# Router scores of the last layer as 64 more columns of the bottleneck product

**Profiler page.** How to read it: one execution, slowest core, us unless ns; L and a number is a source line. 1 busy time by engine, 2 the same in 40 slices (tenths; PEclk the granted TensorE clock), 3 DMA queues, 4 the chain that set the end, 5 groups by cost and what they waited for, 6 DMA issues and landing times.

```text
span 421.3 us, 6169 instructions; the slowest of 8 cores (420.4 to 421.3 us)
## 1 busy us (share of the span) xinstructions
PE 414.5 (98%) x2203; PEld 218.0 (52%) x2203; DVE 354.0 (84%) x781; ACT 272.5 (65%) x541; POOL 1.3 (0%) x10
## 2 busy tenths in 40 slices
PE   8999999999999999999999999999999999999996
PEld 3444444454455545555545555555555555556664
DVE  1779986982589999799995989999989999999764
ACT  2749664233256654666645868999989898899230
POOL 1000000000000000000000000000000000000000
PEclk9999999999999999999999999999999999999999
DMA  7899998471836777586772341274546575664001
GB/s 131 267 302 266 262 251 242 107 174 50 186 84 171 193 188 193 89 188 188 170 178 33 100 101 51 66 177 109 142 116 134 154 203 143 167 174 120 2 1 50
DMA packets 18782, 62.36 MB, mean 148 GB/s; under 512 B 2368, under 2 KB 2752, under 8 KB 18752
## 3 DMA queue, kind: packets, MB, share of 16 engines
q1 hardware_dynamic: 18752, 61.98, 57.3%
HBM read 61.45 MB, written 0.52 MB: 147 GB/s over the span
## 4 chain that ended last, share of the span: by engine, by line
PE 95%; DMA 2%; DVE 1%; ACT 0%; issue 0%; SPq 0%; DVEq 0%
PE psum L1096 49%; PE psum L1051 14%; PE psum L1173 10%; PE psum L1202 9%; PE psum L1188 7%; PE psum L1107 2%; DMA v_mem<-in_ctx_t 2%; PE psum L1215 1%; PE psum L1127 1%; PE psum L1065 1%; PE psum L1303 0%; PE psum L1296 0%; DVE h L961 0%; DVE c_mem L834 0%; PE psum L1327 0%
## 5 line engine op out<-in xcount | busy, mean ns | idle before, releaser
L1096 PE MATMUL psum<-w_mem,c_mem 128*128 128x512 f16 x768 | 169.7, 379 | 1.0 <-DVE w_mem L839 0.6
L1096 PEld LDWEIGHTS psum<-w_mem,c_mem 128*128 128x128 f16 x768 | 75.0, 98 | 88.7 <-DVE w_mem L839 1.1
L653 DVE SCALAR_TENSOR_TENSOR w_mem<-stage,w_mem 128x1024 f16<-128x1024 f32 x84 | 100.3, 1219 | 1.1 <-ACT w_mem L477 0.2
L480 ACT ACTIVATE w_mem<-stage 128x1024 f16<-128x1024 f32 x80 | 82.1, 1069 | 2.0 <-DMA stage<-in_wblk 1.1
L527 ACT ACTIVATE junk<-psum 128x128 bf16<-128x128 f32 x96 | 25.4, 281 | 51.2 <-PE psum L1096 51.2
L1173 PE MATMUL psum<-k_mem,q_mem 128*128 128x512 f16 x192 | 46.7, 379 | 0.0
L1051 PE MATMUL psum<-w_mem,h_mem 128*128 128x512 f16 x192 | 44.1, 379 | 0.0
L616 ACT ACTIVATE c_mem<-psum 128x512 f16<-128x512 f32 x64 | 34.8, 598 | 13.2 <-PE psum L1188 13.1
L1096 PE MATMUL psum<-w_mem,ht 128*128 128x512 f16 x192 | 42.9, 379 | 0.0
L859 DVE CUSTOM_DVE_ANT_0 w_mem<-psum,maskt 128x1024 f32<-128x1024 f32 x32 | 38.9, 1217 | 3.6 <-issue 3.3
L922 DVE TENSOR_TENSOR c_mem<-psum,c_mem 128x512 f16<-128x512 f32 x64 | 41.1, 684 | 0.4 <-ACT c_mem L616 0.4
(11 more groups left out here) (164 smaller groups left out, 396.9 us busy)
## 6 DMA issues: line engine op xcount, KB each, us to landing
stage<-in_wblk SPq DMA_DIRECT2D x92, 512.0 KB, 5.4
k_mem<-in_ctx_kn SPq DMA_DIRECT2D x8, 512.0 KB, 7.3
v_mem<-in_ctx_t SPq DMA_DIRECT2D x5, 512.0 KB, 6.7
stage<-in_wblk SPq DMA_DIRECT2D x8, 256.0 KB, 8.8
v_mem<-in_ctx_t SPq DMA_DIRECT2D x6, 256.0 KB, 8.7
stage<-in_wra SPq DMA_DIRECT2D x1, 544.0 KB, 8.5
xa<-in_x SPq DMA_DIRECT2D x1, 512.0 KB, 6.9
stage<-in_lora_b SPq DMA_DIRECT2D x1, 512.0 KB, 8.3
```

Of the source, the lines that this page charges most:

```text
L480: nc.scalar.activation(parts(q, 0), staged(q), ACT.Copy, scale=WSC).then_inc(w_hi, 1)
L653: nc.vector.scalar_tensor_tensor(parts(q, 1), staged(q), WSC, parts(q, 0), ALU.mult, ALU.subtract)\
L1096: ins = nc.tensor.matmul(bank[u % UNIT_BANKS], left, w[r][:, k, :], start=(k == 0 and (l, r) == PASSES[0]), stop=(k == KC - 1 and (l, r) = ...
```

**Starting point.**

| what | value |
|---|---|
| timed executions | 422.76, 489.1 and 503.22 us |
| profiled execution | 423.09 us |
| span of its slowest core | 421.3 us (all cores 420.4 to 421.3) |
| TensorE matmuls busy | 414.5 us, 98% |
| VectorE busy | 354.0 us, 84% |
| ScalarE busy | 272.5 us, 65% |
| GpSimd busy | 1.3 us, 10 instructions |
| granted TensorE clock | 0.998 to 1.000 of full speed on every core |
| chain that ended last | TensorE 95%, DMA 2%, VectorE 1% |

**Reference program.**

```python
def _L1_ffn_ref(x, A_w, B_w, Wq_w, keys):        # x: layernorm of the residual, 1024 wide
    ...
    q = jnp.einsum('bsd,rd->bsr', x, Wq_w)       # ROUTER_DIM = 16
    scores = jnp.einsum('bsr,er->bse', q, keys)  # NUM_EXPERTS = 64
    top_vals, top_idx = jax.lax.top_k(scores, TOP_K)      # TOP_K = 16
    top_w = jax.nn.softmax(top_vals, axis=-1)
    gate = jnp.sum(jax.nn.one_hot(top_idx, NUM_EXPERTS, dtype=top_w.dtype) * top_w[..., None], axis=-2)
    z = jnp.einsum('bsd,nd->bsn', x, A_w)        # 64 experts x rank 8 = 512
    z = z.reshape(*z.shape[:-1], NUM_EXPERTS, RANK)
    z_gated = (z * gate[..., None]).reshape(*z.shape[:-2], BOTTLENECK)
    out = jnp.einsum('bsn,on->bso', z_gated, B_w) * SCALING
    return out
```

**Modification.** GpSimd multiplies the router's query weight and the keys into one 1,024 x 64 matrix, `mix`: 16 products and 15 sums of 128 x 512 float32 elements, between the projections. To do this it uses the memory of the mask for the products and `h` for the keys, which are now loaded to all 128 partitions (4 KB on each). The weight and keys are loaded earlier, the mask later and only after the last sum. GpSimd then splits `mix` into two float16 parts in front of the columns of A, which stand 576 apart now instead of 512. TensorE's query product and the product with the keys go away, and the first half of `z` has 320 columns instead of 256. VectorE and ScalarE read the scores from PSUM; there is one more small VectorE instruction, which takes the weight's scale out. The second half of `z` is finished before the gated first half is turned.

```diff
+        wa_s = [k_mem[:, 2 * l * BLK:2 * l * BLK + KC * WIDE].rearrange("p (k n) -> p k n", k=KC) for l in range(2)]
...
+        z_half = [z_bank[0][:, NX:NX + BOT // 2], z_bank[1][:, BOT // 2:BOT]]
+        sco = z_bank[0][:, 0:NX]
...
-                    if q == FIRST["K1"]:
+                    if q == FIRST["Q2"] + 1:
+                        sp.dma_start(wq[:, :], wqr).then_inc(router_in, 16)
+                        sp.wait_ge(h_turned, 4)
+                        sp.dma_start(h[:, :], keys_t.rearrange("r e -> (r e)").unsqueeze(0).broadcast_to([P, RD * NX]))\
+                            .then_inc(router_in, 16)
+                    if q == FIRST["Q6"]:
+                        sp.wait_ge(mix_summed, RD)
                         sp.dma_start(maskt[:, :], mask).then_inc(mask_in, 16)
-                        sp.dma_start(wq[:, :], wqr).then_inc(router_in, 16)
-                        sp.dma_start(keys[:, :], keys_t).then_inc(router_in, 16)
...
+                pool.wait_ge(router_in, 32)
+                nc.gpsimd.tensor_scalar(wq[:, :], wq[:, :], WSC, None, ALU.mult).then_inc(mix_scaled, 1)
+                pool.wait_ge(mix_scaled, 1)
+                mix_s, prod_s = (m[:, :].rearrange("p (k n) -> p k n", k=KC) for m in (mix, maskt[:, 0:KC * NX]))
+                for r in range(RD):
+                    row = h[:, r * NX:(r + 1) * NX].unsqueeze(1).broadcast_to([P, KC, NX])
+                    factors = wq[:, :].rearrange("p (k r) -> p k r", k=KC)[:, :, r:r + 1].broadcast_to([P, KC, NX])
+                    if r:
+                        pool.wait_ge(mix_summed, r)
+                    nc.gpsimd.tensor_tensor(prod_s if r else mix_s, row, factors, ALU.mult).then_inc(mix_made, 1)
+                    pool.wait_ge(mix_made, r + 1)
+                    if r == 0:
+                        pool.sem_inc(mix_summed, 1)
+                    else:
+                        nc.gpsimd.tensor_tensor(mix_s, mix_s, prod_s, ALU.add).then_inc(mix_summed, 1)
+                pool.wait_ge(mix_summed, RD)
+                pool.wait_ge(scored, TILES // 2)
+                nc.gpsimd.tensor_copy(wa_s[0][:, :, 0:NX], mix_s).then_inc(mix_split, 1)
+                pool.wait_ge(mix_split, 1)
+                nc.gpsimd.tensor_tensor(wa_s[1][:, :, 0:NX], mix_s, wa_s[0][:, :, 0:NX], ALU.subtract).then_inc(mix_split, 1)
...
+                    if (item, c) == (A_ITEM, PIECES - 1):
+                        act.wait_ge(scored, 5 * HG)
...
-                act.wait_ge(rq_done, 1)
-                nc.scalar.activation(rq[:, :], rq_bank[0:RD, 0:P], ACT.Copy, scale=IWSC).then_inc(rq_copied, 1)
                 act.wait_ge(exp2_ask, 1)
-                nc.scalar.activation(ex2, sco, ACT.Exp, scale=st[:, 19:20], bias=sc2[:, 0:1]).then_inc(exp2_done, 1)
+                nc.scalar.activation(ex2, sco, ACT.Exp, scale=st[:, 16:17], bias=sc2[:, 0:1]).then_inc(exp2_done, 1)
...
+                dve.wait_ge(mix_split, 2)
...
-                dve.wait_ge(sc_done, 1)
-                link.mark(nc.vector.tensor_copy(sco, rq_bank[:, 256:256 + NX]))
                 root_scale()
-                chain_wait()
+                dve.wait_ge(z_done, 1)
+                dve.sem_inc(gate, 1)
                 link.mark(nc.vector.max(m16[:, 0, :], sco))
                 root_step()
-                chain_wait()
-                link.mark(nc.vector.match_replace(rep2a, m16[:, 0, :], sco, -BIG))
                 root.wait()
                 root_square()
                 chain_wait()
+                link.mark(nc.vector.match_replace(rep2a, m16[:, 0, :], sco, -BIG))
+                root_scale()
+                chain_wait()
                 link.mark(nc.vector.max(m16[:, 1, :], rep2a))
-                root_scale()
                 root_step()
                 root.wait()
-                nc.vector.tensor_scalar(sc2[:, 0:1], m16[:, 0, 0:1], -1.0, gain, ALU.mult, ALU.mult).then_inc(exp2_ask, 1)
+                root(nc.vector.tensor_scalar(gain_w, gain, IWSC, None, ALU.mult))
+                nc.vector.tensor_scalar(sc2[:, 0:1], m16[:, 0, 0:1], -1.0, gain_w, ALU.mult, ALU.mult).then_inc(exp2_ask, 1)
...
-                pe.wait_ge(wq_lo, 1)
-                wq_v = [x[:, :].rearrange("p (k n) -> p k n", k=KC) for x in wq_s]
-                wa, wb = blocks("A", KC), blocks("B", BC)
-
-                def rq_pass(l, r, chunks):
+                wb = blocks("B", BC)
+
+                def z_pass(half, l, r, chunks=range(KC)):
+
+                    first = half * (NX + BOT // 2)
+                    dst = z_half[1] if half else z_bank[0][:, 0:NX + BOT // 2]
                     for k in chunks:
-                        ins = nc.tensor.matmul(rq_bank[0:RD, 0:P], wq_v[l][:, k, :], ht[r][:, k, :],
-                                               start=(k == 0 and (l, r) == (0, 0)), stop=(k == KC - 1 and (l, r) == (0, 1)))
-                    return ins
-
-                def z_pass(half, l, r, chunks=range(KC)):
-                    cols = slice(half * BOT // 2, (half + 1) * BOT // 2)
-                    for k in chunks:
-                        ins = nc.tensor.matmul(z_bank[half][:, cols], ht[l][:, k, :], wa[r][:, k, cols],
+                        ins = nc.tensor.matmul(dst, ht[l][:, k, :], wa_s[r][:, k, first:(WIDE if half else NX + BOT // 2)],
                                                start=(k == 0 and (l, r) == (0, 0)), stop=(k == KC - 1 and (l, r) == (1, 0)))
                     return ins
 
 
                 split_wait(pe, "A")
+                pe.wait_ge(mix_split, 2)
                 for c in range(2):
                     pe.wait_ge(h_hi, 5 + c)
-                    for l in range(2):
-                        rq_pass(l, 0, range(4 * c, 4 * c + 4))
-                    z_pass(0, 0, 0, range(4 * c, 4 * c + 4))
+                    for r in range(2):
+                        z_pass(0, 0, r, range(4 * c, 4 * c + 4))
                 for c in range(2):
                     pe.wait_ge(h_lo, 5 + c)
-                    ins = rq_pass(0, 1, range(4 * c, 4 * c + 4))
-                ins.then_inc(rq_done, 1)
-                z_pass(0, 0, 1, range(3 * KC // 4))
-                pe.wait_ge(rq_copied, 1)
-                nc.tensor.matmul(rq_bank[:, 256:256 + NX], rq[:, :], keys[:, :], start=True, stop=True).then_inc(sc_done, 1)
-                z_pass(0, 0, 1, range(3 * KC // 4, KC))
-                z_pass(0, 1, 0).then_inc(z_done, 1)
+                    ins = z_pass(0, 1, 0, range(4 * c, 4 * c + 4))
+                ins.then_inc(z_done, 1)
 
                 def turn_z(half):
                     pe.wait_ge(zg_done, half + 1)
 
                 z_pass(1, 0, 0)
                 z_pass(1, 0, 1)
+                z_pass(1, 1, 0).then_inc(z_done, 1)
                 turn_z(0)
-                z_pass(1, 1, 0).then_inc(z_done, 1)
                 split_wait(pe, "B")
                 y_half(0, 0)
                 turn_z(1)
```

More of the change, by code:

```diff
@@ L103 @@
             SPLIT_WITH[t] += (SPLITS.index(BESIDE_O[t]),)
+WIDE = NX + W512
 FIRST_O_END = SPLITS.index((FIRST_O, PIECES - 1))
@@ L119 @@
 LATE_TURNED = {1: len(NORMED) - 4, 4: len(NORMED) - 3, 8: len(NORMED) - 2, 9: len(NORMED) - 1}
-ROUTER_WITH = 3 * HG + 1
 ONE_TURN = 18
@@ L232, in build @@
         wq = sb("wq", [P, KC * RD], F32)
-        wq_s = [sb(f"wq_s{l}", [P, KC * RD], F16) for l in range(2)]
-        keys = sb("keys", [RD, NX], F32)
-        rq = sb("rq", [RD, P], F32)
+        mix = sb("mix", [P, KC * NX], F32)
         m16 = sb("m16", [P, 2, 8], F32)
@@ L240, in build @@
         sq_sum = sb("sq_sum", [P, 2], F32)
-        sco, rep2a, rep2b, ex2, gt = (c_mem[:, 4 * BOT + 2 * NX * i:4 * BOT + 2 * NX * (i + 1)].bitcast(F32)
-                                      for i in range(5))
+        rep2a, rep2b, ex2, gt = (c_mem[:, 4 * BOT + 2 * NX * i:4 * BOT + 2 * NX * (i + 1)].bitcast(F32)
+                                      for i in range(4))
         zg = c_mem[:, 0:2 * BOT].bitcast(F32)
@@ L267, in normed_bank @@
             return bank[7] if m >= ONE_TURN else bank[3 + m % 2]
-        h4_bank, rq_bank, z_bank, zt_bank, y_bank = [bank[0], bank[1]], bank[6], [bank[3], bank[4]], bank[5], [bank[0], bank[1]]
+        h4_bank, z_bank, zt_bank, y_bank = [bank[0], bank[1]], [bank[3], bank[4]], bank[5], [bank[0], bank[1]]
+        z_half = [z_bank[0][:, NX:NX + BOT // 2], z_bank[1][:, BOT // 2:BOT]]
+        sco = z_bank[0][:, 0:NX]
         mean_bank = bank[4][:, 0:1]
@@ L307, in build @@
         share_done, share_used = sem("share_done"), sem("share_used")
-        wq_hi, wq_lo, rq_done, rq_copied, sc_done = (
-            sem(n) for n in ("wq_hi", "wq_lo", "rq_done", "rq_copied", "sc_done"))
+        mix_scaled, mix_made, mix_summed, mix_split = (
+            sem(n) for n in ("mix_scaled", "mix_made", "mix_summed", "mix_split"))
         exp2_ask, exp2_done, z_done, zg_done = sem("exp2_ask"), sem("exp2_done"), sem("z_done"), sem("zg_done")
@@ L319, in staged @@
         def staged(q):
-            return stage[:, q % RING_W, 0:columns(q)]
```

(14 more changed lines are left out.)

**Outcome.** Run time went up by 12.2%.

The changed kernel took 473.39 us (median of 6, 470.79 to 476.89) where the kernel before takes about 423 (422.76 to 423.14 in its three undisturbed executions of that comparison; its other three took 450.78, 489.1 and 503.22): a ratio of 1.1224 (95% interval 1.1182 to 1.1266). I had predicted 422.4.

What follows compares the result with a forecast made beforehand. TensorE was taken to bound the projections, so only the last 18 us could change: search about 0.6 us earlier, extra scale some 0.2 us back, last product at about 411.7; minus 0.4 us, 422.8 to 422.4, range 420.8 to 425.2 us.

Steps and rivals of the forecast that it cites:

- TensorE bounds the projections: Projection stage: TensorE is occupied throughout, 28.01 of 30.00 us where GpSimd's work would go.
- VectorE has little left: Projection stage, beside TensorE: VectorE is busy for 25.77 of 30.00 us where GpSimd's work would go.
- the warning that GpSimd could slow VectorE: Projections: 31 GpSimd passes might slow nearly full VectorE or hold back mask and loads; about 430 us, slower-by-over-2% chance 0.04.
- costs nothing: Projections: moving work to GpSimd frees and costs nothing if done before the late mask is needed and VectorE isn't slowed.
- slack absorbs part: Projections: 20% on VectorE over some 45 us would be 9 us, part of it absorbed, giving about 430 us.
- its case of 430 us: Projections: GpSimd's passes slow VectorE or delay mask and loads until TensorE waits; about 430 us, slower-by-over-2% chance 0.04.
- The late mask: Behind GpSimd's work: costs nothing if GpSimd finishes before the mask is needed; holding it back was part of the 430 us case.
- The sum for the end: Last 18 us, from h to the last product: earlier scores and last product, minus 0.4 us, from 422.8 to 422.4.

**Why the prediction was wrong.**

**The main cause.** GpSimd's 31 passes over 512 elements, which multiply the router's weight with its keys, hold VectorE's instructions, and TensorE starves for VectorE's results. With one product left of the 31 passes, and all else of the change in place, the kernel took 422.85 us against 422.81 for the kernel before; with all of them it took 448 us where nothing else lowered the clock, and 473.39 in the first comparison, the one that the forecast was for. While GpSimd works, VectorE's instructions of four elements with two inputs take 429 to 726 ns in the mean instead of 162, and the weight splits (which make the low float16 part of a weight) 1818 instead of 1217. One key or query unit takes 9.7 to 12.1 us instead of 5.6, and TensorE waits 16.0 us in four places in the first profiled execution and 16.9 in another.

**Where the 50 us of the comparison went.** 25 of them are the change's own: 448.1 against 423.05 us in the executions without another disturbance. 16.9 us are TensorE's waits. The other 8 are the clock around them: TensorE's granted clock was 0.77 from 150 to 180 us and 0.81 from 188 to 200, so between its levels of 1.2 and 2.4 GHz it ran below the upper one right behind each wait. The four units of 24 matmuls took 7.56, 6.29, 6.55 and 7.35 us instead of 5.34, which is 6.4 us, and the four turns of four matmuls 1.1 instead of 0.60, which is 2.0. VectorE's delay alone, made by 20 extra VectorE instructions in the kernel before with GpSimd idle, gave the same: 17.4 us of waits and 448.84 us.

The remaining 25 us are a level of 0.81 on top of that. In the first profiled execution it came on all eight cores between 160 and 162 us, about where TensorE's second wait begins and while GpSimd worked, and it lasted to about 321 us on one die and 357 on the other, from about 194 us on without a break and with TensorE occupied throughout. It isn't shown to be the change's. The changed kernel also ran without it, on all eight cores. In another execution of the changed kernel one die had a lowered clock (0.87 from 120 to 142 us) before GpSimd's passes began. The kernel before had a lowered clock in some executions too, on one pair of cores down to 0.82 with 505 us, and three of its six executions in the first comparison took 450.78 to 503.22 us. What speaks for a link is that in the first comparison it came in all six executions of the changed kernel, on all cores but one pair in two of them (that pair took 444.0 to 445.6 us), and that in the profiled one it began inside the starved stretch. Why it came so regularly there stays open.

**Step by step.**

- That TensorE bounds the projections and VectorE has little left was right, and so was the warning that GpSimd could slow VectorE. The step that failed is that moving the work to GpSimd "costs nothing" as long as it does not slow VectorE: I took that condition as met, and it was not; the work cost 25 us. I priced the contention as a share of VectorE's time, 20% over 45 us with part of it absorbed, which gave 430 us at a chance of 0.04. It isn't a share. Each unit ends with a chain of eleven small dependent instructions, and every second one waits for the end of a pass of 1.06 to 1.27 us. The chain took about 7.4 us instead of 2.2, and the splits behind it half as long again, so VectorE's work for a unit about doubled.
- The second step that failed: I took it that slack absorbs part. From 150 to 180 us VectorE had been busy for 25.77 of 30 us, so it had 0.8 us of room in a unit of 5.6. And the turn of a unit follows the chain directly, so TensorE waits for its last instruction.
- The forecast, and its case of 430 us too, had no term for TensorE's clock. Behind each wait the matmuls ran slower, which made 8 of the 25 us.
- The late mask was no cost. TensorE showed no wait for it, and with one product instead of the 31 passes, and the mask still 41 us later than before, the time didn't move.
- The sum for the end was right in sign and a little small: from the first router or z matmul to the last product it is 0.5 us shorter (8.15 us instead of 8.65) where 0.4 was forecast, and from the first turn of `h` to the first store 0.6. That this shortens the kernel was not borne out. With one product instead of the 31 passes the ratio was 1.0001 (0.9991 to 1.0012) and the mean span of all cores 420.42 us against 420.49, so nearly all of the gain is lost ahead of the end; where is not shown.

**What to carry to other kernels.**

Before work is moved to an idle GpSimd, look at what VectorE does beside it: its instructions with two SBUF inputs, and its small dependent ones above all. As an estimate from the two chains traced here, beside GpSimd passes with two inputs, price a chain as half its instructions times the length of one GpSimd pass (in the changed kernel six of eleven were held and 2.2 us grew to 7.4). Then ask whether TensorE waits for the end of the chain; the busy share of either engine doesn't show it. The same passes started 80 us earlier, beside the values' products, cost 9.6 us instead of 25, and 8.5 us of that were one wait, for a result behind such a chain. GpSimd fills in the same place, which read nothing, cost about 4.5 us (427.36 us in one execution).

**What the runs showed of the hardware that I had not expected.**

- The hold works both ways, and the two engines took turns. A pass of GpSimd took 1.06 us (product) or 1.27 us (sum) beside small VectorE instructions and 1.82 to 2.13 us beside a weight split, and the split 1.82 us in the mean instead of 1.22.
- A fill by GpSimd, which reads nothing, held VectorE's instructions with one SBUF input (745 and 533 ns instead of 170 and 166) and left those with two inputs alone (163 ns).
- The steady 0.81 takes pairs of cores: 0.917 on two cores beside 0.976 to 0.981 on the other two of the same die, in each of two executions. The Trainium skill, page "TensorE: Matmul & The Clock Gate", section "Seeing it yourself", describes a current limiter that sets a whole die to 13/16 of the clock, 0.81, when three of its cores run dense matmuls. The size agrees, and in the first profiled execution all cores came to 0.81 together and each die left it as a whole. That it takes the whole die, and whenever three cores are dense, doesn't agree with the pairs, nor with eight cores at 0.999 to 1.00 for 421 us in the kernel before; there the measurement decides.
- In two traces four waits of 2.5 to 5.7 us lowered the clock only around themselves: with 17.4 us of waits made by VectorE alone, and with 16.9 us in the changed kernel without the long stretch, the second unit of 24 matmuls behind the last wait took 5.34 us again.
